# Attention block: row maxima from 64-row score matmuls, turned in float32

### What does this kernel compute?

```python
xn = _layernorm(x)
q, k, v = (einsum('ntc,hdc->nhtd', xn, w) for w in (w_q, w_k, w_v))
a = einsum('nhtd,nhsd->nhts', q, k) / 8            # 16 heads, d = 64
a = where(causal, -inf, a)                          # s > t
y = einsum('nhts,nhsd->nthd', softmax(a, axis=3), v).reshape(n, t, -1)
out = x + y @ w_o + ffn(xn)
```

### What does the change do?

The approximate scores are made from the projections' own float16 high tiles, without the stack: each head is a matmul over 64 rows, head 0 on rows 0 to 63 and head 1 on rows 64 to 127, each writing a PSUM bank of its own. The low part of Q no longer takes part in them. They come in three groups (places 0, 2 and 4 of a slot) in place of five; each group waits for the reduction of the group before. The tile of high and low parts has three buffers in place of two. The maxima stay float32 in a tile of 128 columns, zeros behind the first eight, are turned in float32, and the copy out of PSUM does the scaling and the rounding to float16. The turn stands right behind the first scores of a slot in place of behind the job and the approximate scores.

```diff
--- before.py
+++ after.py
@@ -40,6 +40,15 @@
     LIFT = 8.0 * float(np.log(64.0))
     BIG = -1.0e30
     LOWEST = -3.0e38
+
+
+
+    GROUPS = [[(3, 0)], [(2, 0), (0, 384)], [(1, 0)]]
+    MAXES = len(GROUPS)
+
+    def group_at(place):
+        return {0: 0, 2: 1, 4: 2}.get(place)
+
     HALF = T // 2
 
 
@@ -132,6 +141,16 @@
         done = listing(False, True)
         k0, h0 = job_base(NB - 1, False) + len(done), hi_base(NB - 1, False) + sum(k in WITH_HI for k, _ in done)
         return [(kind, which, k0 + k, h0, (k0 + k) % 2) for k, (kind, which) in enumerate(EPILOGUE)]
+
+    def k_high_numbers():
+
+        found = {which: h for kind, which, _, h, _ in numbered_prologue() if kind == "K"}
+        for n in range(NB):
+            for row in numbered(n, n == 0, n == NB - 1).values():
+                found.update({PAIRS * n + which: h for kind, which, _, h, _ in row if kind == "K"})
+        return found
+
+    k_high = k_high_numbers()
 
     def o_before(base, last):
 
@@ -193,7 +212,8 @@
         xT_lo = sb("xT_lo", [P, T], f16)
 
         KH, QH, KL, QL = range(4)
-        qk = sb("qk", [P, 2, 4, T], f16)
+        QB = 3
+        qk = sb("qk", [P, QB, 4, T], f16)
         SB = 4
 
         K_ST, Q_ST, Q_MX, K_MX = range(4)
@@ -201,8 +221,7 @@
         VW = D + 1
         v_hi = sb("v_hi", [P, QUADS, TT, 4, VW], f16)
         v_lo = sb("v_lo", [P, QUADS, TT, 4, D], f16)
-        mx = sb("mx", [P, 2, 2 * TT], f32)
-        mx16 = sb("mx16", [P, 2, 2 * TT], f16)
+        mx = sb("mx", [P, 2, P], f32)
         mrow = sb("mrow", [2 * TT, 2, P], f16)
         p32 = sb("p32", [P, 2, CH * 512], f32)
         p_hi = sb("p_hi", [P, 2, CH * 512], f16)
@@ -224,7 +243,7 @@
 
 
         def turned_to(p):
-            return approx_bank[(CH * p + CH - 1) % 2][0:2 * TT, 0:P // 2].bitcast(f16)
+            return approx_bank[1][:, 0:P]
 
         x_in = [sem(f"x_in{n}") for n in range(NB)]
         w_in_qk = sem("w_in_qk")
@@ -243,7 +262,6 @@
         mrow_in = [sem(f"mrow_in{s}") for s in range(SB)]
         approx_done = sem("approx_done")
         max_done = sem("max_done")
-        mx16_done = sem("mx16_done")
         turned = sem("turned")
         mrow_done = sem("mrow_done")
         score_done = sem("score_done")
@@ -310,7 +328,7 @@
 
 
             def stack_up(g, p, done):
-                b, s = p % 2, p % SB
+                b, s = g % QB, p % SB
                 sp.wait_ge(job_read, done)
                 sp.sem_inc(sp_on, 1)
                 if positive(g - SB + 1):
@@ -380,7 +398,8 @@
 
             pool.memset(v_hi[:, :, :, :, D:VW], 1.0).then_inc(consts, 1)
             pool.memset(wout[:, :, :], 0.0).then_inc(consts, 1)
-            pool.wait_ge(consts, 12)
+            pool.memset(mx[:, :, 2 * TT:P], 0.0).then_inc(consts, 1)
+            pool.wait_ge(consts, 13)
             pool.memset(stack[D:D + 1, :, K_MX, :, :], MSC).then_inc(consts, 1)
 
 
@@ -458,9 +477,10 @@
                                                     ACT.Copy, scale=1 / WS)
                     last.then_inc(hi_done, 1)
                 else:
-                    if positive(g - 1):
-                        act.wait_ge(stacked[(which - 2) % SB], 96 * uses(n, which - 2))
-                    nc.scalar.activation(qk[:, which % 2, QH if kind == "Q" else KH, :], src[:, :], ACT.Copy,
+                    if positive(g - QB + 1):
+                        act.wait_ge(stacked[(which - QB) % SB], 96 * uses(n, which - QB))
+                        act.wait_ge(approx_done, 2 * MAXES * (g - QB + 1))
+                    nc.scalar.activation(qk[:, g % QB, QH if kind == "Q" else KH, :], src[:, :], ACT.Copy,
                                          scale=1 / WS).then_inc(hi_done, 1)
 
             def exp(g, p, c):
@@ -591,7 +611,7 @@
                             1 / WS, v_hi[:, q, 2 * half + j, :, 0:D], ALU.mult, ALU.subtract)
                     last.then_inc(job_read, 1)
                 elif kind in "QK":
-                    b, (hi, lo) = which % 2, ((QH, QL) if kind == "Q" else (KH, KL))
+                    b, (hi, lo) = (PAIRS * n + which) % QB, ((QH, QL) if kind == "Q" else (KH, KL))
                     V.scalar_tensor_tensor(qk[:, b, lo, :], src[:, :], 1 / WS, qk[:, b, hi, :],
                                            ALU.mult, ALU.subtract).then_inc(job_read, 1)
                 elif kind == "Y":
@@ -614,30 +634,22 @@
                     V.tensor_tensor(res[:, :, :], src[:, :].rearrange("p (i c) -> p i c", c=C),
                                     xs[:, bass.ds(m * TT, TT), :], ALU.add).then_inc(job_read, 1)
 
-            def maxes(g, p, c):
-
-                src, b = approx_bank[(CH * p + c) % 2], p % 2
-                dve.wait_ge(approx_done, CH * g + c + 1)
-                at = 0
-                for h, j in PARTS[c]:
-                    i = TT - 1 - j
-                    w = (i + 1) * P
-                    last = V.tensor_tensor_reduce(src[:, at:at + w], src[:, at:at + w], maskb[:, T - w:T], 1.0, LOWEST, ALU.add, ALU.max,
-                                                  mx[:, b, h * TT + i:h * TT + i + 1])
-                    at += w
+            def maxes(g, group):
+
+                for h in range(2):
+                    dve.wait_ge(approx_done, 2 * (MAXES * g + group) + h + 1)
+                    for i, at in GROUPS[group]:
+                        src, w = approx_bank[h], (i + 1) * P
+                        last = V.tensor_tensor_reduce(src[:, at:at + w], src[:, at:at + w], maskb[:, T - w:T], 1.0, LOWEST, ALU.add, ALU.max,
+                                                      mx[:, g % 2, h * TT + i:h * TT + i + 1])
                 last.then_inc(max_done, 1)
-                if c == CH - 1:
-                    dve.wait_ge(max_done, CH * g + CH)
-
-                    V.tensor_scalar(mx16[:, b, :], mx[:, b, :], -1 / MSC, LIFT / MSC, ALU.mult, ALU.add).then_inc(mx16_done, 1)
-
 
             def max_rows(n, p):
                 g = PAIRS * n + p
                 dve.wait_ge(turned, g + 1)
                 if positive(g - 1):
                     dve.wait_ge(mrow_in[(p - 2) % SB], 16 * uses(n, p - 2))
-                V.tensor_copy(mrow[:, p % 2, :], turned_to(p)).then_inc(mrow_done, 1)
+                V.tensor_scalar(mrow[:, p % 2, :], turned_to(p)[0:2 * TT, :], -1 / MSC, LIFT / MSC, ALU.mult, ALU.add).then_inc(mrow_done, 1)
 
             def p_low(g, p, c):
                 s = slice(c * 512, (c + 1) * 512)
@@ -669,8 +681,8 @@
                         V.scalar_tensor_tensor(win_lo[:, :], win_raw[:, :], WS, win_hi[:, :], ALU.mult, ALU.subtract).then_inc(w_lo_done, 1)
                     if job[:2] in APPROX_READ:
                         p = APPROX_READ.index(job[:2])
-                        for c in range(CH):
-                            maxes(p, p, c)
+                        for group in range(MAXES):
+                            maxes(p, group)
                         if p < 2:
                             max_rows(0, p)
                         if p == 1:
@@ -696,8 +708,8 @@
                             y_norm(PAIRS * n + slot - 1, slot - 1, 1)
                         if c == 4:
                             y_norm(PAIRS * n + slot, slot, 0)
-                        if not (last and slot + 3 >= PAIRS):
-                            maxes(PAIRS * n + slot + 3, slot + 3, c)
+                        if group_at(c) is not None and not (last and slot + 3 >= PAIRS):
+                            maxes(PAIRS * n + slot + 3, group_at(c))
                         if c - 1 in LOW_DVE and not (last and slot + 1 >= PAIRS):
                             p_low(PAIRS * n + slot + 1, slot + 1, c - 1)
                         for job in table[slot, c]:
@@ -773,32 +785,36 @@
                         last = nc.tensor.transpose(dst[:, i * P:(i + 1) * P], oT[:, i * P:(i + 1) * P], id32[:, :])
                 last.then_inc(job_done, 1)
 
-            def approx(n, p, c):
+            def approx(n, p, group):
+
+                g = PAIRS * n + p
+                if group == 0:
+                    pe.wait_ge(hi_done, k_high[g] + 1)
+                if positive(MAXES * g + group):
+                    pe.wait_ge(max_done, MAXES * g + group)
+                if group == 0 and positive(g):
+                    pe.wait_ge(mrow_done, g)
+                for i, at in GROUPS[group]:
+                    w = (i + 1) * P
+                    done = []
+                    for h in range(2):
+                        r = slice(h * D, (h + 1) * D)
+                        done.append(mm(approx_bank[h][:, at:at + w], qk[r, g % QB, QH, i * P:(i + 1) * P], qk[r, g % QB, KH, 0:w], True, True))
+                for one in done:
+                    one.then_inc(approx_done, 1)
+
+            def turn_maxima(g, p):
+                if g == 0:
+                    pe.wait_ge(consts, 14)
+                pe.wait_ge(max_done, MAXES * (g + 1))
+                nc.tensor.transpose(turned_to(p), mx[:, p % 2, :], id32[:, :]).then_inc(turned, 1)
+
```

(37 more changed lines are left out.)

### Where does the old version spend its time?

How to read it: one execution, slowest core, us unless ns; L and a number is a source line. 1 busy time by engine, 2 the same in 40 slices (tenths; PEclk the granted TensorE clock), 3 DMA queues, 4 the chain that set the end, 5 groups by cost and what they waited for, 6 DMA issues and landing times.

```text
span 677.6 us, 21209 instructions
## 1 busy us (share of the span) xinstructions
PE 612.9 (90%) x7312; PEld 420.0 (62%) x7312; DVE 594.2 (88%) x1949; ACT 555.5 (82%) x1107; POOL 454.5 (67%) x521
## 2 busy tenths in 40 slices
PE   3368999999999999999999999999999999999784
PEld 1025676667666776677756766677666666667562
DVE  5787999999999999999989999899999989899732
ACT  3238898879988898889988899789988799789771
POOL 3005697758876687658876587658876588667882
PEclk9769999999999999999999999999999999999897
DMA  8432333343234343434334333433343234423200
GB/s 252 96 93 49 87 85 79 84 95 94 66 95 95 78 102 74 96 92 101 77 81 94 80 93 82 94 84 85 87 94 88 71 96 95 95 68 91 49 2 16
DMA packets 67595, 58.27 MB, mean 86 GB/s; under 512 B 8608, under 2 KB 67104, under 8 KB 67488
## 3 DMA queue, kind: packets, MB, share of 16 engines
q1 hardware_dynamic: 67488, 56.91, 35.0%
HBM read 4.32 MB, written 2.10 MB: 9 GB/s over the span
## 4 chain that ended last, share of the span: by engine, by line
DVE 35%; PE 34%; SPq 13%; DMA 8%; issue 8%; POOL 1%; ACT 1%; DVEq 0%; POOLq 0%
DVE approx L625 11%; PE job L722 11%; PE score L722 9%; DMA stack<-qk 8%; PE y L722 6%; PE approx L722 5%; DVE qk L595 5%; SPq L322 4%; SPq L321 4%; DVE y L652 3%; DVE mx L625 3%; DVE v_lo L589 3%; DVE yT L598 3%; DVE mx L632 2%; PE job L757 2%
## 5 line engine op out<-in xcount | busy, mean ns | idle before, releaser
L391 POOL TENSOR_TENSOR p_lo<-p,p_hi 128x512 f16<-128x512 f32 x256 | 305.5, 1195 | 157.3 <-ACT p_hi L477 157.2
L625 DVE CUSTOM_DVE_ANT_0 approx<-approx,maskb 128x512 f32<-128x512 f32 (+3 forms) x512 | 242.8, 507 | 26.9 <-PE approx L722 24.8
L470 ACT ACTIVATE p<-score 128x512 f32<-128x512 f32 x320 | 192.3, 601 | 62.7 <-PE score L722 59.1
L722 PE MATMUL score<-stack 128*128 128x512 f16 (+7 forms) x1024 | 223.7, 302 | 0.5 <-ACT p L470 0.4
L477 ACT ACTIVATE p_hi<-p 128x512 f16<-128x512 f32 x320 | 204.3, 639 | 1.7
L722 PE MATMUL y<-v_hi,p_hi 128*128 128x65 f16 x1280 | 150.6, 195 | 4.3 <-POOL p_lo L391 2.4
L722 PE MATMUL y<-v_lo,p_hi 128*128 128x64 f16 x1280 | 150.7, 194 | 0.0
L722 PE MATMUL y<-v_hi,p_lo 128*128 128x65 f16 x1280 | 150.5, 194 | 0.0
L722 PE MATMUL approx<-stack 128*128 128x512 f16 (+3 forms) x512 | 124.2, 305 | 25.1 <-DMA stack<-qk 20.0
L722 PEld LDWEIGHTS y<-v_hi,p_hi 128*128 128x128 f16 x1280 | 120.6, 98 | 22.5 <-issue 3.2
L722 PEld LDWEIGHTS y<-v_lo,p_hi 128*128 128x128 f16 x1280 | 119.2, 99 | 8.5 <-issue 0.5
(11 more groups left out here) (78 smaller groups left out, 965.9 us busy)
## 6 DMA issues: line engine op xcount, KB each, us to landing
stack<-qk SPq DMA_DIRECT2D x384, 128.0 KB, 2.5
xs<-x_dram SPq DMA_DIRECT2D x8, 256.0 KB, 5.6
out_dram<-res SPq DMA_DIRECT2D x8, 256.0 KB, 2.6
stack<-mrow SPq DMA_DIRECT2D x64, 2.0 KB
w_raw<-wqT_dram SPq DMA_DIRECT2D x1, 512.0 KB, 4.0
w_raw<-wkT_dram SPq DMA_DIRECT2D x1, 512.0 KB, 5.9
w_raw<-wvT_dram SPq DMA_DIRECT2D x1, 512.0 KB, 6.8
w_raw<-wo_dram SPq DMA_DIRECT2D x1, 512.0 KB, 8.1
```

The costliest lines, as they stand in the source:

```text
L391: pool.tensor_tensor(p_lo[:, p % 2, s], p32[:, p % 2, s], p_hi[:, p % 2, s], ALU.subtract).then_inc(p_lo_pool, 1)
L470: nc.scalar.activation(p32[:, p % 2, c * 512:(c + 1) * 512], score_bank[(CH * p + c) % 2][:, :], ACT.Exp, scale=SCALE).then_inc(exp_done, 1)
L625: last = V.tensor_tensor_reduce(src[:, at:at + w], src[:, at:at + w], maskb[:, T - w:T], 1.0, LOWEST, ALU.add, ALU.max, mx[:, b, h * TT + ...
L722: return nc.tensor.matmul(o, l, r, start=start, stop=stop)
```

### What were the times without the change?

| | before |
|---|---|
| median of 3 runs | 677.85 us |
| profiled execution | 679.47 us, span 677.6 us |
| TensorE busy | 612.9 us (90%) |
| VectorE busy | 594.2 us (88%) |
| ScalarE busy | 555.5 us (82%) |
| GpSimd busy | 454.5 us (67%) |
| DMA, mean share of 16 engines | about 35% |
| from 140 to 300 us: TensorE, VectorE, ScalarE, GpSimd busy | 155.21, 150.08, 141.55, 115.31 us |
| granted TensorE clock, 140 to 300 us | 1.00 |
| chain that ended last | DVE 35%, PE 34%, SPq 13%, DMA 8%, issue 8% |
| matmuls of approximate scores (page) | 124.2 us busy; 25.1 us idle before them, 20.0 of it until DMA stack<-qk |

### What was expected?

The prediction took TensorE and VectorE together to bound the steady part. Setting shape changes and the turn's stall against head overlap and vanished transfer stalls, it expected about 0.15 us more a pair, 64 times, 10 us more: 688 us, range 660 to 714.

### Did it help?

New time over old: 1.0148, so slower.

The changed kernel takes 688.11 us (median of 4 runs, 687.20 to 689.12), the kernel before 677.85 us on the same chip. The ratio of the times is 1.0148, 95% interval 1.0120 to 1.0175: about 10 us slower, small but clear of noise.

A forecast was written before the change was run, and what follows sets the result against it.

The forecast's parts named there:

- The sign: Direction of the result: slower was given a chance of 0.60, the same 0.10, faster 0.30.
- 0.15 us a pair: Net loss expected over all costs and gains in each of 64 pairs, 10 us more in all.
- the first group waits for the maxima's copy as well: First group of approximate scores: it waits for VectorE's copy of the turned maxima; no size of its own.
- A pair's length: Steady part of the kernel before: about 9.1 us, from 160 us over 17.6 pairs.
- The estimate of 8.0 us of VectorE work a pair: VectorE in the steady part: falls to 8.0 us a pair without the float16 scaling, the maxima's copy staying about as long.
- VectorE loses 0.56 us a pair: Float16 scaling of the maxima on VectorE: it goes, saving 0.56 us a pair.
- the faster outcome: 659 us, chance of faster 0.30: full head overlap, cheap shape changes between row halves, VectorE's saving shortening pairs by 0.3 us.
- About 0.1 us a change of shape, 0.6 us a pair: TensorE's array shape changes six times a pair, at about 0.1 us each: 0.6 us a pair.
- up to 0.53 us goes: Approximate scores on TensorE: overlapping the two heads' 64-row matmuls saves up to 0.53 us of 1.07 us a pair.
- even or 0.1 to 0.3 us worse: TensorE's work a pair, after overlap, shape changes and float32 turn: even or 0.1 to 0.3 us more.
- The stall of the turn behind the first scores: Turn directly behind the next pair's first scores: TensorE waits for VectorE's maxima, 0.3 to 0.6 us.
- The stalls on the stack transfers: Approximate scores' waits for stack transfers: they go, set against the costs; 25.1 us in the whole run before.

### Why the time came out as forecast, and by another route

The prediction gave 688 us with 660 to 714 around it, and the time was 688.1. The sign was reasoned, the exact hit is luck: the forecast was a sum of small costs and gains in each of 64 pairs, 0.15 us a pair, and the main cost turned out to be another one, once per sequence. In the order in which the runs took them apart, the float32 turn gave 15.0 us (678.7 to 663.7), the rest of the change without the stop took back 11.2 (to 674.9), and the stop took 13.2 (to 688.1). Taken apart in another order the shares could differ.

**The main cause: the first group's wait for the copy of the maxima, once per sequence.** In the changed kernel the first group of a pair's approximate scores overwrites the bank of the turned maxima and so waits until VectorE has copied them out. In slot 1 of each sequence VectorE normalises the next sequence before that copy, 1.75 us, and TensorE stands still for about 1.5 us (8.7 us in six stops between 140 and 560 us); behind two of them its granted clock fell as well, to 0.83 over 10 us in both, where the kernel before had 1.00 in the one compared. With the order of those two VectorE steps exchanged and nothing else, the changed kernel took 674.9 us in place of 688.1. The same exchange in the kernel before, where the part that needs the copy comes a place later, gave 680.9 us against 678.4: no gain. The prediction named this wait in half a sentence ("the first group waits for the maxima's copy as well") but priced it as part of 0.15 us on each of 64 pairs. It named the normalisation ahead of the maxima, but didn't ask what it does ahead of the copy in the one slot of a sequence that has it.

**A pair's length.** The prediction divided 160 us by 17.6 pairs. The profile's groups had 88 maxima of 512 columns, two per pair, in 420 us: 44 pairs, 9.5 us each, not 9.1. The estimate of 8.0 us of VectorE work a pair leaned on this and was too low as well (150.1 us over 16.8 pairs, less 0.56, is 8.4); no later term of its sum did.

**"VectorE loses 0.56 us a pair" was right as a reading, but the sum gave it no value.** It entered only the faster outcome, with 0.3 us a pair. With the float32 turn alone the kernel took 663.7 us, 15.0 us less than the kernel before, 0.23 us a pair; VectorE's busy time went from 594.2 to 566.2 us. TensorE's wait before the turn shrank at the same time, from 23.8 to 2.3 us between 60 and 640 us, and the run doesn't separate the two. Most of the 0.56 us was no work but a hold-up beside GpSimd. In the kernel before, from 60 to 640 us, 16 of 60 of these scalings took 0.17 us; the other 44 started while a GpSimd operation ran, took up to 0.97 us, and every one of them ended within 0.06 us of that operation's end. In the whole change the saving is hidden: VectorE is busy for 593.5 us. The low part of the softmax weights on VectorE now takes 930 ns in the mean in place of 726, and the maxima of 512 and 384 columns 716 and 579 in place of 692 and 558, which over 64 pairs is 13 us and 6 us.

**"About 0.1 us a change of shape, 0.6 us a pair" and "up to 0.53 us goes" were right for TensorE, and their sum was taken as even or 0.1 to 0.3 us worse.** It came out even: with both heads' scores made over all 128 rows, so that there is neither a change of shape nor an overlap, the kernel took 689.3 us against 688.1. Taken apart they are large. With both heads on the same 64 rows, so that the changes stay and the overlap goes, it took 709.9 us: the overlap is worth 21.8 us (0.34 us a pair) and the six changes cost 20.6 us (0.32 us a pair, 0.05 us each), give or take the few us by which that kernel's runs scatter. Both terms were mis-sized in the same way, by pricing TensorE's time as the kernel's time, and the errors cancelled. The Trainium skill, TensorEngine Tiling (Array Packing), Key Properties, says that tiles work in parallel and that changing the tiling mode drains TensorE; the trace agrees with both, by 0.39 us for two matmuls that take 0.59 us one after the other, and by the weight loads of the value matmuls behind them: from 60 to 640 us these wait 107 times, 23.7 us, with half rows, and 5 times, 1.4 us, with full rows.

**The stall of the turn behind the first scores, forecast as 0.3 to 0.6 us a pair.** There was one, 18.5 us in 43 pairs, 0.43 us each. But the kernel before had 20.8 us in 44 (13.1 and 3.2 us on the maxima, 4.5 us on issue), so the wait itself did not grow: what the new place takes away in distance, the dropped scaling gives back. The prediction counted it as new.

**The stalls on the stack transfers went, as forecast**, 23.3 us before the weight loads and 9.2 us before the matmuls in 420 us. No run took them away alone, so what that was worth is not shown. The queue and DMA had 21% of the last chain, and TensorE's share rose from 34% to 50%.

**The faster outcome** was put at 659 us, if the heads overlap fully, a change of shape costs little, and VectorE's saving shortens a pair by 0.3 us. The overlap came (0.39 us for two matmuls of 512 columns in place of 0.59), and the other two conditions nearly held (0.05 us a change, 0.23 us a pair). The kernel was slower all the same, through the stop and the rest below.

**What stays open.** Without the stop the changed kernel takes 674.9 us, and with the float32 turn alone the kernel before takes 663.7: the rest of the change (scores from the projections' tile in three groups, their order and waits) still costs about 11 us. In the changed kernel the half rows aren't it, since full rows take the same time; it was not tried with the stop removed. The wait before the turn is a candidate: 29.8 us from 60 to 640 us without the stop, and 2.3 us in the kernel with the float32 turn alone, which turns behind the job and the approximate scores. The run that moved the turn a place later was to settle this, and took 737.0 us, with two new waits: before the exact scores, whose row of maxima then left behind the stack transfers, and before the second group. The slower VectorE operations are another candidate that no run isolated.

### What carries over to other kernels?

When a wait moves one place earlier, look at every form of the place and not only the common one: an operation that an in-order engine does once in eight slots ahead of the producer becomes a stop of nearly its whole length, and here seven such stops, one for each sequence but the last, hid a change that otherwise gains. Try the parts of a change one by one: one part of this one gave 15 us, one was neutral, and one wait took back 13 us. A saving on one engine is worth its trace time only where that engine alone sets the pace; here 0.52 us of overlap a pair was worth about 0.34. And before counting a small operation's recorded time as its work, look at its shortest record: 0.17 us here, where the mean was 0.56.

### What did the hardware show that was not expected?

- A stop of TensorE of 1.5 us was followed by some 3 us at the lower clock: 0.62 us in place of 0.38 us for a 512-column matmul, from 301.97 us on, and 0.42 us again at 305.04 us. The granted clock over 10 us was 0.83 behind this stop and behind the one of 1.44 us before 458.19 us. Behind the other five, of 1.44 to 1.58 us, it stayed at 1.00 (from 222 to 232 us behind the one before 223.54 us). With full rows an equal stop of 1.57 us left it at 1.00 too. So the price of such a stop is not the stop alone, and differs between equal stops.
- Six changes between full and half rows a pair cost about 0.05 us of kernel time each, though the trace shows about 0.1 us for each on TensorE: two 512-column matmuls in full rows start 0.22 us apart (296.97 and 297.19 us of the changed kernel), and the half-row matmul behind them starts 0.31 us later, at 297.50 us.
- A VectorE operation that starts while GpSimd is at work can be recorded until GpSimd's operation ends. Two scalings of eight columns in the kernel before, the first with a GpSimd operation about to end, the second with one under way until 123.65 us:

```profile
74.72 1.16 POOL L391 TENSOR_TENSOR p_lo<-p,p_hi 128x512 f16<-128x512 f32 x1
75.85 0.17 DVE L632 TENSOR_SCALAR mx<-mx 128x8 f16<-128x8 f32 x1
...
122.49 1.16 POOL L391 TENSOR_TENSOR p_lo<-p,p_hi 128x512 f16<-128x512 f32 x1
122.71 0.96 DVE L632 TENSOR_SCALAR mx<-mx 128x8 f16<-128x8 f32 x1
```

- VectorE's subtraction for the low part of the weights took 0.68 to 1.50 us in the changed kernel, with the same shape. The Trainium skill, GPSIMD Engine Reference, Specifications, says that GpSimd shares its SBUF interfaces with VectorE, with contention where a VectorE instruction has two SBUF inputs, as this one has. The trace agrees: of 60 from 60 to 640 us, those of 0.74 us or less start with no GpSimd operation under way or at most 0.2 us before its end, and those of 0.93 us or more start 0.38 us or more before it (at 99.82 us, 1.04 us long, beside one that ends at 100.31 us). No run took GpSimd's work away, so what this costs the kernel is not shown.
